# Dividing an attention's output with its dimensions on partitions

**Profile.** One profiled execution on the slowest core, in us unless ns is written; L12 is line 12 of the kernel. 1 busy time (PEld: TensorE's weight loads), 2 busy tenths in 40 slices (PEclk: granted clock), 3 DMA queues, 4 the chain that ended last, 5 costly groups with the idle time before them and its releaser, 6 DMA issues. The chain is left out here.

```text
span 1072.1 us, 16259 instructions
## 1 busy us (share of the span) xinstructions
PE 856.1 (80%) x6154; PEld 516.8 (48%) x6160; DVE 521.8 (49%) x1259; ACT 433.7 (40%) x658; POOL 221.9 (21%) x291
## 2 busy tenths in 40 slices
PE   3897985147874899985988899998678797499698
PEld 2562442125552356643436356665544475144376
DVE  4786845745624357604522555552165314476322
ACT  4362762022433235532541444444257342167432
POOL 5200000002840038840000045554300300000000
PEclk9796996666997859968899899999879699599799
DMA  5820003050000000001300400000050220410000
GB/s 162 201 48 0 1 1 138 1 206 1 1 1 1 1 1 1 2 1 25 96 2 1 190 1 2 1 1 1 15 147 2 39 53 1 172 50 2 0 1 10
DMA packets 10348, 42.33 MB, mean 39 GB/s; under 512 B 2040, under 2 KB 6008, under 8 KB 8904
## 3 DMA queue, kind: packets, MB, share of 16 engines
q1 hardware_dynamic: 9968, 40.12, 12.3%
q10 hardware_dynamic: 304, 1.18, 0.3%
HBM read 37.10 MB, written 4.19 MB: 39 GB/s over the span
## 5 line engine op out<-in xcount | busy, mean ns | idle before, releaser
L292 PE MATMUL ps<-arena 96*128 96x256 bf16 (+4 forms) x1472 | 270.1, 435 | 25.1 <-DMA arena<-context_q_scratch 8.6
L292 PEld LDWEIGHTS ps<-arena 32*128 32x128 f32 (+2 forms) x1472 | 168.7, 175 | 79.8 <-DVE negmax L684 22.0
L953 DVE TENSOR_REDUCE negmax<-ps 128x1 f32<-128x512 f32 (+1 forms) x160 | 106.5, 686 | 101.9 <-PE ps L292 101.1
L684 DVE TENSOR_REDUCE negmax<-ps 128x1 f32<-128x512 f32 (+1 forms) x192 | 126.3, 686 | 45.9 <-PE ps L292 42.6
L934 ACT ACTIVATE probs<-ps 128x512 f32<-128x512 f32 x140 | 80.3, 597 | 121.4 <-PE ps L292 121.2
L667 ACT ACTIVATE probs<-ps 128x1024 f32<-128x1024 f32 x96 | 97.7, 1019 | 43.3 <-PE ps L292 42.7
L292 PE MATMUL ps<-xnT,weights_odd 128*128 128x512 f32 x160 | 78.3, 625 | 2.2 <-PEq L105 1.4
L1683 ACT ACTIVATE probs<-ps,weights_odd 128x512 f32<-128x512 f32 x64 | 44.0, 687 | 63.3 <-PE ps L292 63.3
L906 POOL TENSOR_TENSOR arena<-probs,consts 128x256 f32<-128x256 f32 x32 | 20.4, 636 | 227.0 <-ACT probs L934 226.9
L350 PE MATMUL ps<-consts,xn 128*128 128x128 f32 x40 | 10.9, 427 | 68.1 <-DVE xn L315 68.1
L628 PE MATMUL ps<-probs,big_v 128*32 128x256 f32 x768 | 62.3, 397 | 2.2 <-ACT probs L667 1.7
(11 more groups left out here) (264 smaller groups left out, 1288.4 us busy)
## 6 DMA issues: line engine op xcount, KB each, us to landing
weights_odd<-in_w_L1f SPq DMA_DIRECT2D x1, 5120.0 KB, 14.8
weights_odd<-in_w_L2f SPq DMA_DIRECT2D x1, 4954.0 KB, 15.4
weights_odd<-in_w_L3f SPq DMA_DIRECT2D x1, 4180.0 KB, 15.0
weights_even<-in_w_L1x SPq DMA_DIRECT2D x1, 3594.0 KB, 11.6
arena<-q_scratch SPq DMA_DIRECT2D x24, 96.0 KB
arena<-context_q_scratch SPq DMA_DIRECT2D x24, 96.0 KB
context_k_scratch<-yT SPq DMA_DIRECT2D x4, 384.0 KB, 3.9
weights_even<-in_w_L2x SPq DMA_DIRECT2D x1, 1056.0 KB, 8.1
```

Of the source, the lines that this page charges most:

```text
L292: return nc.tensor.matmul(out, lhsT, rhs, start=start, stop=stop, skip_group_check=skip)
L684: nc.vector.tensor_reduce(negmax[:, chunk % 2, t, j:j + per_bank], ps[:, n % 2, :].rearrange("p (a k) -> p a k", k=Lk), AX, MAX, negate=Tr ...
L953: nc.vector.tensor_reduce(into, scores, AX, MAX, negate=True).then_inc(*reduced.up())
```

**Timings so far.**

| | before |
|---|---|
| time, median of 3 runs (lowest to highest) | 1079.67 us (1079.56 to 1080.35) |
| profiled execution: its time / its span | 1073.88 us / 1072.1 us |
| mean granted TensorE clock | 0.868 |
| PE (matmul) busy | 856.1 us, 80% |
| PEld (weight load) busy | 516.8 us, 48% |
| DVE (VectorE) busy | 521.8 us, 49% |
| ACT (ScalarE) busy | 433.7 us, 40% |
| POOL (GpSimd) busy | 221.9 us, 21% |

**Computes.**

```python
a = softmax(einsum('bhsd,bhtd->bhst', q, k) * D ** (-0.5), axis=-1)
if causal:
    a = a * (arange(t)[None, :] > arange(s)[:, None])
o = einsum('bhst,bhtd->bhsd', a, v)
o = o.transpose(0, 2, 1, 3).reshape(B, S, H * D)
x_out = x + o @ W_out + b_out          # layer 2: x + gate * (o @ Wo + bo)
```

**Modification.** VectorE divides in bank 6 where the output lies. Event N has three parts on VectorE: two reciprocals of 128x128, of the sums of each half of the queries, into `out_sb`, and one multiplication of 128x256 by them into `outT`, which holds the output with its dimensions on partitions. With R = 4 the parts stand at the sums' step and the two after it, with R = 2 the second and third both stand at the step after it. The copy (E), the transposes (O) and the passes of `turn_y` in these three attentions go; the next chunk's V waits for the multiplication (`out_done`) in the place of the copy. `project_out` takes `outT` as it is.

```diff
--- before.py
+++ after.py
...
@@ -757,15 +760,14 @@
                     events.append(("SU", s))
                 n, i = divmod(s - behind - n_steps, n_steps)
                 if i == 0:
-                    events += [("O", n - 1)] * (0 <= n - 1 < len(chunks)) + [("V", n)] * (0 <= n < len(chunks))
+                    events += [("V", n)] * (0 <= n < len(chunks))
                 n, i = divmod(s - behind - n_steps - n_steps // 2, n_steps)
                 if i == 0:
-                    events += [("W", n), ("E", n)] * (0 <= n < len(chunks))
+                    events += [("W", n), ("N", 3 * n)] * (0 <= n < len(chunks))
                     m = s // n_steps - 1
                     events += [("T", m)] * (0 <= m < len(chunks))
-            turns = [e for e in events if e[0] in "TO"]
-            before = {e: turns[i - 1] for i, e in enumerate(turns) if i}
-
+                elif 0 <= n < len(chunks):
+                    events += [("N", 3 * n + k) for k in (1, 2) if i == (k if R == 4 else 1)]
             def half(n, w=S):
                 return slice(n * w, (n + 1) * w)
 
@@ -780,12 +782,6 @@
             with together() as block:
                 @block.tensor
                 def _(pe):
-                    def turn_bank_free(event):
-                        if event in before:
-                            kind, n = before[event]
-                            done = shift_ready if kind == "T" else out_done
-                            pe.wait_ge(done.sem, done.at(n + 1))
-
                     def scores_by_query(s):
                         chunk, r, j = s_step(s)
                         b, g = chunks[chunk]
@@ -829,7 +825,8 @@
 
                     def turn_shift(n):
                         pe.wait_ge(parts_ready.sem, parts_ready.at(n + 1))
-                        turn_bank_free(("T", n))
+                        if n:
+                            pe.wait_ge(shift_ready.sem, shift_ready.at(n))
                         turned = ps[:, 7, 0:P].bitcast(BF16)
                         for t in range(2):
                             last = nc.tensor.transpose(turned[:, tokens(t)], row_parts[:, n % 2, t, :], identb)
@@ -840,7 +837,7 @@
 
                     def weigh_values(n):
                         if n >= 1:
-                            pe.wait_ge(out_copied.sem, out_copied.at(n))
+                            pe.wait_ge(out_done.sem, out_done.at(n))
                         for r in range(rounds):
                             pe.wait_ge(probs_ready.sem, probs_ready.at(n_steps * n + R * (r + 1)))
                             last = weigh_round(n, r)
@@ -874,13 +871,6 @@
                             last = weigh(ps[at:at + SLOT, 6, S:2 * S], ones[:, :], fold(n, at // slot), at, False, True)
                         last.then_inc(*summed.up())
 
-                    def turn_out(n):
-                        pe.wait_ge(out_copied.sem, out_copied.at(n + 1))
-                        turn_bank_free(("O", n))
-                        for t in range(2 if D == 8 else 4):
-                            last = nc.tensor.transpose(ps[:, 7, tokens(t)], out_sb[:, n % 2, tokens(t)], ident)
-                        last.then_inc(*out_turned.up())
-
                     for kind, n in events:
                         if kind == "SU":
                             both(n)
@@ -890,8 +880,6 @@
                             weigh_values(n)
                         elif kind == "W":
                             sum_over_keys(n)
-                        elif kind == "O":
-                            turn_out(n)
 
                 @block.gpsimd
                 def _(pool):
@@ -933,12 +921,6 @@
                                 act.wait_ge(folded.sem, folded.at(u - ring + 1))
                             nc.scalar.activation(prob(u), ps[:, 3 + u % 3, :], ACT.Exp, scale=scale) \
                                 .then_inc(*probs_ready.up())
-                        elif kind == "E":
-                            act.wait_ge(summed.sem, summed.at(n + 1))
-                            if n >= 2:
-                                act.wait_ge(out_turned.sem, out_turned.at(n - 1))
-                            cols = slice(0, S if D == 8 else 2 * S)
-                            nc.scalar.copy(out_sb[:, n % 2, cols], ps[:, 6, cols]).then_inc(*out_copied.up())
 
                 @block.vector
                 def _(dve):
@@ -959,22 +941,18 @@
                                     dve.wait_ge(shift_turned.sem, shift_turned.at(chunk - 1))
                                 chain(dve, dve_step, nc.vector.tensor_copy(hi, m))
                                 nc.vector.tensor_tensor(lo, m, hi, SUB).then_inc(*parts_ready.up())
-                        elif kind == "O":
+                        elif kind == "N":
+                            n, part = divmod(n, 3)
                             b, g = chunks[n]
-                            dve.wait_ge(out_turned.sem, out_turned.at(n + 1))
-                            turned = ps[:, 7, 0:S].rearrange("p (t j s) -> p t j s", t=2, s=slot)
-                            r_ = rden[:, :, 0:R]
-                            if D == 8:
-                                sums = turned[:, :, :, 8]
+                            inverse = out_sb[:, n % 2, 0:S]
+                            if part < 2:
+                                dve.wait_ge(summed.sem, summed.at(n + 1))
+                                nc.vector.reciprocal(inverse[:, tokens(part)], ps[:, 6, S + part * P:S + (part + 1) * P]) \
+                                  .then_inc(*inverted.up())
                             else:
-                                sums = ps[:, 7, S:2 * S].rearrange("p (t j x) -> p t j x", t=2, x=slot)[:, :, :, 0]
-                            chain(dve, dve_step, nc.vector.reciprocal(r_, sums))
-                            into = y[g * R * D // 512]
-                            at = g * R * D % 512
-                            dst = into[:, 2 * b:2 * b + 2, at:at + R * D].rearrange("p t (j d) -> p t j d", d=D)
-                            rb = r_.unsqueeze(3).broadcast_to([P, 2, R, D])
-                            nc.vector.tensor_tensor(dst, turned[:, :, :, 0:D], rb, MUL).then_inc(*out_done.up())
-
+                                dve.wait_ge(inverted.sem, inverted.at(2 * n + 2))
+                                nc.vector.tensor_tensor(outT(g)[:, b * S:(b + 1) * S], ps[:, 6, 0:S], inverse, MUL) \
+                                  .then_inc(*out_done.up())
 
         masked = arena[:, 4096:6144].rearrange("p (u a q) -> p u a q", u=8, a=2)
 
@@ -1022,21 +1000,13 @@
                 return arena[:, at:at + S]
             return qT, kT, value, fold
 
-        def turn_y(groups, group0=0, bias=None, y=y):
-
-            items = []
-            for g in range(groups):
-                def product(bank, g=g):
-                    for t in range(NT):
-                        last = nc.tensor.transpose(bank[:, tokens(t)], y[:, t, tokens(g)], ident)
-                    return last
-
-                def take(act, bank, g=g):
-                    if bias is None:
-                        return nc.scalar.copy(yT[:, group0 + g, :], bank)
-                    return nc.scalar.activation(yT[:, group0 + g, :], bank, ACT.Identity, bias=bias)
-                items.append(("act", product, take))
-            products(items)
+        def turn_y(bias):
+
+            def product(bank):
+                for t in range(NT):
+                    last = nc.tensor.transpose(bank[:, tokens(t)], y[:, t, 0:P], ident)
+                return last
+            products([("act", product, lambda act, bank: nc.scalar.activation(yT[:, 0, :], bank, ACT.Identity, bias=bias))])
 
         def residual(dve, bank, t, bias, dst, gate, src=None):
 
@@ -1046,13 +1016,13 @@
                 return nc.vector.tensor_tensor(dst[:, t, :], tmp[:, t, :], src[:, t, :], ADD)
             return nc.vector.scalar_tensor_tensor(dst[:, t, :], tmp[:, t, :], gate, src[:, t, :], MUL, ADD)
 
-        def project_out(Wo, groups, bias, dst, gate, src=None, meanwhile=None):
+        def project_out(Wo, groups, bias, dst, gate, src=None, meanwhile=None, outT=lambda g: yT[:, g, :]):
 
             items = []
             for t in range(NT):
                 def product(bank, t=t):
                     for g in range(groups):
-                        last = mm(bank[:, 0:P], yT[:, g, tokens(t)], Wo[:, g * P:(g + 1) * P], g == 0, g == groups - 1)
+                        last = mm(bank[:, 0:P], outT(g)[:, tokens(t)], Wo[:, g * P:(g + 1) * P], g == 0, g == groups - 1)
                     return last
 
                 def take(dve, bank, t=t):
@@ -1354,14 +1324,15 @@
 
             def mha(pre, src, causal, kvT, Lk):
 
+                def outT(g):
+                    return y[:, g, :]
                 qT, kT, value, fold = rows32(w(pre + "wq"), w(pre + "wk"), w(pre + "wv"), xnT[:, :], kvT, Lk)
                 if causal:
```

(23 more changed lines are left out.)

**Forecast.** TensorE was taken to set the pace in the three attentions, its weighing now waiting for VectorE's division. The terms -12.1 - 4.6 + 12 + 10.5 gave +5.8 us, so 1085.5 us, range 1070 to 1097.

**Outcome.** Change in run time: +0.63%.

The changed kernel took 1087.91 us (median of 5 runs, 1083.55 to 1090.99) against 1079.67 us before (median of 5, 1079.04 to 1081.51): ratio 1.0063, 95% interval 1.0032 to 1.0094, slower by 8.2 us. The profiled execution took 1087.91 us too; the one of before, 1073.88 us, lies 5.8 us under its median, so the two traces stand 14.0 us apart.

The account below looks back on a forecast made before the run.

Parts of the forecast that it names:

- The main cause: In the three attentions, the next weighing waits for VectorE's division and no longer for the copy; slower, chance 0.66.
- The wide reciprocal: On VectorE, two per chunk: about 6 ns a column, so 128 columns take an estimated 0.93 us.
- the other side: Wide reciprocal at 0.3 us: heads of 64 pay nothing, first attention 4.6 us, kernel near 1067.5 us; faster, chance 0.27.
- Layer 2's attention: Heads of 64: weighing at 699.1 instead of 698.29, +0.8 us x 15 chunks = +12 us.
- small gaps: Between VectorE's reduces, reciprocals and multiply before the weighing; with them the order takes 3.85 us.
- The part that the transposes were to give: Each chunk loses four transposes, 0.58 us from their start to that of the weighing behind them.
- First attention of layer 1: Heads of 32, 256 keys: weighing at 286.15 instead of 284.67, +1.5 us x 7 = +10.5 us.
- the transposes taken out there bring nothing: In the first attention of layer 1, removing the transposes gains no time.
- Second attention of layer 1: Four steps between sums and weighing suffice for the division; it keeps its gain, 8 x 0.58 = -4.6 us.
- The four passes: Passes that turn the whole output, removed: 1.94 us plus 1.09 us before each, 4 x 3.03 = 12.1 us gained.
- The sum: Whole kernel: -12.1 - 4.6 + 12 + 10.5 = +5.8 us, giving 1085.5 us.

**Why the prediction was right, and where its steps missed.**

Forecast were 1085.5 us, slower by 5.8; measured were 1087.9, slower by 8.2. The direction and its main cause held, several terms did not.

**The main cause.** Bank 6 holds the output while VectorE divides it, so the next chunk's weighing on TensorE waits for two wide reciprocals and a multiplication in VectorE's order. With that wait taken away (odd chunks in another bank, every reciprocal kept) the kernel took 1057.4 us for the 1087.9, and a chunk of layer 2 took 7.02 us for 8.12. Of these 30.5 us, 15.1 are in layer 2's attention, at the full clock with and without the wait, and 12.7 in the first attention of layer 1, where part of the clock came back too. That the reciprocals' length makes most of it was shown by a copy of 0.28 us in their place, which leaves the division out: 1060.2 us. The loss of the whole kernel lies in the first attention of layer 1: with that one alone put back as before, the kernel took 1071.6 us, less than the kernel before (ratio 0.9940, interval 0.9908 to 0.9971).

**The wide reciprocal.** Estimated at 0.93 us from reciprocals of 4 and 8 columns, it took 0.939 us. This step held, and with it the other side fell, in which it would have cost 0.3 us and the kernel 1067.5 us. With the copy of 0.28 us in its place the kernel took 1060.2 us: layer 2's attention, which that other side had put at nothing, came out 3.8 us shorter than before the change.

**Layer 2's attention.** Forecast +0.8 us a chunk, +12 us in all; measured +0.51 us, +6.9 us. The mechanism was right, the size was off: from the reduce to the weighing the five lengths add up to 3.65 us and 0.20 us was added for small gaps, 3.85 us in all, and the starts in the trace after give 3.60 us. The gaps are not there: a reduce of 0.68 us was followed 0.61 us later by the reciprocal, sooner than it was long. With 3.60 us the same sum gives 0.52 us a chunk. The part that the transposes were to give, 0.58 us a chunk, is confirmed: without the wait a chunk took 0.59 us less than before the change.

**First attention of layer 1.** Forecast +10.5 us, measured +21.4 us: the step with the largest miss. It was counted with TensorE at the full clock. The granted clock fell from full to half behind a wait of 1.86 us, at 274.1 us, and stayed there to the attention's end, and a chunk took 10.13 us, not 6.49. With transposes of a constant put into the wait the clock stayed full through the steady chunks and a chunk took 7.40 us. So the wait costs 0.91 us a chunk (forecast 1.5, too much for the same reason as in layer 2: 4.02 us from reduce to weighing and not 4.6), and the half clock costs 15.3 us in this attention, of which the prediction had nothing. It had also said that the transposes taken out there bring nothing, and gave no reason; in the trace before, the weighing waits 0.38 us for GpSimd's masks. As work that is true: without the wait for the division a chunk took 6.49 us, as before. But work in that place can hold the clock: with four transposes of a constant put back there and the wait left in, the clock was full from 267.7 to 308.7 us, and the kernel took 1076.6 us. Whether it fell because they were missing stays open, as with a copy of 0.28 us for the reciprocal and no transposes it stayed full from 268.2 to 305.8 us.

**Second attention of layer 1.** Forecast -4.6 us, 0.58 a chunk, as four steps would leave time enough for the division. This step failed: in the trace the weighing still waited 0.38 us for it, and a steady chunk fell from 10.02 to 9.88 us only, against 9.54 us where odd chunks went to another bank. The 5.9 us by which this attention is shorter in the traces are therefore mostly not what the step named. One chunk makes 4.1 us of them, 12.25 us before and 8.12 us after; before, the granted clock fell to half in it, from 454.9 to 465.1 us, and after it stayed full from 420.9 to 492.6 us. How much of the 4.1 us is the clock was not measured.

**The four passes.** Forecast -12.1 us. From the end of an attention's last multiplication to the first product of its projection the traces show 3.35, 4.90 and 6.37 us before and 0.32 us in all three after, 13.7 us less. Some of it came back at half clock: the projection's products in layer 1 took 5.46 and 5.21 us, where they took 3.81.

**The sum.** It came out near the measured time because its two largest errors had opposite signs: 5 us too much in layer 2, 11 us too little in the first attention of layer 1. The measured time lies in the range; that the middle lay only 2.4 us off is luck in part. And the 8.2 us between the medians are less than the 14.0 us between the traces because the execution traced before lies 5.8 us under its median. The kernel before ran from 1070.96 to 1083.09 us in 19 executions on another chip, with a mean granted clock between 0.872 and 0.858.

**What to carry to other kernels.**

Before a copy out of PSUM is dropped in favour of computing there, ask who waits for that bank: the copy took 0.585 us and freed it, two reciprocals, a reduce between them and a multiplication took 3.6 us from the step's reduce. With a second bank the same change gains about 2% (1057.4 us; 1053.0 us with four transposes of a constant as well, which does not stand apart from it); without it, it loses. And when work is taken from TensorE where another engine sets the pace, look at the granted clock in windows of a few us: the work taken away may be what held it.

**What the runs showed of the hardware.**

- Four more transposes of 128x128 per chunk, of a constant into a bank that nobody reads, made a kernel faster: 1087.9 us without, 1076.6 us with four, 1073.1 us with eight, because the granted clock of TensorE stayed at 2.4 GHz through the steady chunks and did not go to 1.2. The Trainium skill ("TensorE: Matmul & The Clock Gate", "Part 4: PE-mode transpose") says that in transpose mode the full clock does not engage and that a transpose does not count as busy time in the same way. Among the matmuls of this loop the windows do not agree: nothing but transposes was added, and the granted clock from 270 to 300 us went from a mean of 0.57 to 1.00. The measurement decides.
- Total busy time does not order these cases. From 270 to 280 us the kernel whose odd chunks go to another bank had TensorE busy for 7.75 of 10 us at the full clock and lost it soon after; the one with a copy in place of each reciprocal had 7.44 and 6.83 us in the two times 10 us from 275 to 295 and kept it to 305.8 us. Nor does the time that TensorE stands still before the weighing: 0.96 us in the one that lost the clock, 1.26 us in the one that kept it. What made the clock fall was not settled.
- A reciprocal of 128x128 from PSUM took 0.939 us, a copy of the same 0.280 us; from 8 to 128 columns that is (939 - 207) / 120 = 6.1 ns a column. The Trainium skill ("VectorE: DVE Perf Modes", "First, the fixed hardware budget") describes a reciprocal as an iterated division with a repeat count of 8; at the 0.96 GHz of that page this gives, if a repeat is taken as one cycle, an estimate of 8.3 ns a column, more than the rows show.
